# The router of two expert layers worked out tile by tile inside the attention loops, with a fixed region of rows per expert

## The chip, the cores and the metric

One core of a Trainium2 chip runs the whole program. The metric is the time of one execution on the device in microseconds. TensorE multiplies, VectorE (DVE) and ScalarE (ACT) work elementwise, GpSimd (POOL) takes powers and issues the indirect transfers, SyncE (SP) issues most of the others.

## The reference, cut to what matters

2048 tokens (64 batches of 32) of 256 values pass through two layers. Each layer is a cross attention, a self attention and a mixture of experts, each on the layer-normalised `x` and added to it. The router picks the best two experts per token:

```
x = x + _L0_xattn_ref(ln(x), ctx, ctx, ...)
x = x + _L0_attn_ref(ln(x), ...)
x = x + _L0_ffn_ref(ln(x), ...)      # 12 experts, 256 -> 2*768 -> 256, top 2, and a shared MLP
x = x + _L1_xattn_ref(ln(x), ctx, ...)
x = x + _L1_attn_ref(ln(x), ...)
x = x + _L1_ffn_ref(ln(x), ...)      # 8 experts, 256 -> 2*512 -> 256, top 2, then Wf
# router 0: logits = (xf @ Wr + br) / 1.5; top 2; softmax over the two
# router 1: softmax(X @ Wg + bg); top 2 of it, with its values as weights
```

## The kernel before, in words

The tokens are 16 tiles of 128 (`NT`). The four attentions are k = 0 to 3, the two routers and expert stages m = 0 and 1. Every engine runs its own program in order and they meet in counting semaphores; all order is written by hand. `attention_pair` interleaves the steps of attentions 0 and 1 (and of 2 and 3) where one ends and the next begins. A step `st` works on several tiles at once: the normalisation of tile st+1 (`tf`), projections of tile st (`ta`), scores of st-1 (`tb`), softmax and weighted sum of st-2 (`tv`), residual of st-3 (`to`). In attention 1 the residual is added straight from the weighted sum. The values go through DRAM each step: SP writes `VS` to `v_rows`, waits for it to land, and issues four reads into `VB`.

The router m works behind attention 2m+1. `router_norm` and `route_step` take statistics, normalise, transpose and multiply tile after tile (`LG`); `route` then decides for all 16 tiles at once with some 45 dependent VectorE operations, ends in a table with the expert of each slot of 128 rows (`slot_e`) and in `pos`, the row of each token and choice in the packed, sorted array `sorted_rows`. Then POOL issues 32 indirect scatters (L515), SP reads tile after tile from it (`XS`, L413), and the experts' results are gathered by the same `pos` (L499). In layer 0 a shared MLP runs before the experts (`shared_group`, four groups of four tiles), beside the scatters. The padding rows are zeroed ahead: ACT's queue issues one such write in every step of attentions 0 and 1 (`zero_sorted_rows`, L555).

Of the kernel before, what the change touches and what calls it, by code (L numbers as in the profile page):

```python
# [40 lines left out]
TAU = 1.5  # L41


def constants():
# [17 lines left out]
    slots = np.broadcast_to(np.arange(M0_TILES, dtype=np.float32), (P, M0_TILES))  # L62
    cols = [("ident", ident), ("row_mask", row_mask), ("causal", causal),
            ("before", before), ("cos", cos), ("sin", sin), ("row0", row0), ("tril", experts.reshape(P, -1)),
            ("ranks", ranks), ("slots", slots)]
# [12 lines left out]
    "stat": ATTN, "mv": ATTN, "var": ATTN, "rstd": ATTN, "xn": ATTN, "xt_ps": ATTN, "xt_sb": ATTN,  # L78
# [9 lines left out]
NORM_TILES = ((0, 4), (4, NT))  # L88
# [3 lines left out]
def build(nc, a, out):  # L92
    ctx = ExitStack()
    with ctx:
# [10 lines left out]
        sorted_rows = [nc.dram_tensor(f"sorted_rows{m}", (n * P, D), F32).ap() for m, n in enumerate((M0_TILES, M1_TILES))]  # L105
# [41 lines left out]
        rstd_all = sb("rstd_all", [P, NT])  # L147
        top8 = sb("top8", [P, 8])
# [18 lines left out]
        LG = sb("LG", [P, NT, E0])  # L167
# [3 lines left out]
        pos = sb("pos", [P, 2, NT], I32)  # L171
        slot_e = sb("slot_e", [1, M0_TILES], I32)
        zeros = sb("zeros", [P, D])
# [23 lines left out]
        pt_flat, pr_flat = PT[:].rearrange("p a g n -> p (a g n)"), PR[:].rearrange("p a n -> p (a n)")  # L197

        def scratch(buf, at, n, e):
            return buf[:, at:at + n * e].rearrange("p (n e) -> p n e", e=e)  # L200

        RA, RB, RO = (scratch(pt_flat, i * NT * E0, NT, E0) for i in range(3))
        RX = scratch(pt_flat, 3 * NT * E0, E0, E0)
        RE = scratch(pr_flat, 0, M0_TILES, E0)
        RM = sb("RM", [P, 2, NT, E0])
        RC = sb("RC", [P, NT, E0])
        r16 = [sb(f"r16_{i}", [P, NT]) for i in range(4)]
        re_ = [sb(f"re_{i}", [P, E0]) for i in range(3)]
# [10 lines left out]
        bank = [*low, pair[:, 0, :], pair[:, 1, :], *high]  # L219

# [21 lines left out]
        def wait_dma(eng, name, k, t):  # L242
            need(eng, s[name][t % 2], dma_count(name, k, t))

        s_load = [new_sem(f"s_load{i}") for i in range(3)]
# [9 lines left out]
        MSEM = ["stat", "mv", "var", "rstd", "xn", "xt_ps", "xt_sb", "xna", "xta", "lg_ps", "lg_sb", "gate", "gate_e", "onehot", "rank_ps",  # L255
                "pos", "scat", "xs", "w1", "w2", "b2", "t_ps", "t_sb", "g_ps", "a_ps", "gate_sb", "u", "hid", "y_ps", "y_sb",
# [36 lines left out]
        def attention_pair(eng, k, body):  # L293


            for st in range(-3 if k == 2 else -1, NT - 1):
                body(k, st)
            for i in range(-1, 3):
                body(k, NT + i)
                body(k + 1, i)  # L300
            for st in range(3, NT + 3):
                body(k + 1, st)

# [30 lines left out]
        def _(sp):  # L334
# [46 lines left out]

            def load_if_new(e, held, dst, table, sem):
# [12 lines left out]
            def expert_step(m, at):  # L395
# [14 lines left out]
                if live(st + 2, mid, n):  # L410
                    n_rows = n_rows if live(st + 1, mid, n) else st + 1
                    need(sp, q["t_ps"], n_rows)
                    sp.dma_start(XS[:, u, :], sorted_rows[m].rearrange("(n p) d -> p n d", p=P)[:, one(row_tile(at, 2, n)), :]  # L413
# [11 lines left out]

            def experts(m):
# [21 lines left out]
        def _(pool):  # L448
# [12 lines left out]
            def attention_step(k, st):  # L461
                tf, tc, ta, tb, tv, to = tiles_of(k, st)
                tm = st + 1
                if k == 2 and live(tm):
# [3 lines left out]
                        in_offset=bass.IndirectOffsetOnAxis(ap=row[:, tm % 2:tm % 2 + 1], axis=0)).then_inc(s["mem"][tm % 2], 16)  # L468
                if live(tf):
                    root("var", "rstd", s, n_before("var", k), tf, tf % 2)  # L470
                if k == 0 and st == 0:
# [59 lines left out]
        def _(act):  # L531
# [229 lines left out]
            def moe(m):  # L761
                q = ms[m]
                token_steps(act, lambda at: route_step(m, at), -1)
                if m == 0:
                    weight_loads()
# [732 lines left out]
```

## Time and profile before

| what | value |
|---|---|
| time, median of 3 runs | 1363.23 us (1362.2 to 1366.15) |
| the profiled execution | 1365.95 us, span 1364.1 us |
| granted TensorE clock, mean | 0.899 of full speed |
| TensorE busy | 1133.4 us (83%) |
| DVE, ACT, POOL busy | 560.0, 476.1, 236.0 us |

The span is the time from the first to the last instruction of the execution that was profiled, the time is that of the whole execution. Busy times are sums over stages with different limits, so the rows further down are read stage by stage.

### The profile page before, as it was taken

To read this page: it belongs to the slowest core of one execution; us is meant where nothing else is said; L and a number is where in the kernel's file an instruction comes from. 1 tells how busy PE (TensorE), PEld (TensorE's weight loads), DVE (VectorE), ACT (ScalarE), POOL (GpSimd) and SP (SyncE) were. 2 spreads that over 40 slices of the span, in tenths; PEclk is the share of its full clock that TensorE was granted. 3 is DMA by queue.
4 is the path that set the end of the run, shared out by engine and by line. 5 is a ranking of instruction groups with operands and counts; after the bars stand their busy time and mean duration, and the time that the engine had idled before them with its cause. 6 is when DMAs were issued, how large, how long until landed. Compare 5 with 4: busy or idle time off the path is not lost.

```text
span 1364.1 us, 31424 instructions
## 1 busy us (share of the span) xinstructions
PE 1133.4 (83%) x10880; PEld 952.7 (70%) x10880; DVE 560.0 (41%) x1677; ACT 476.1 (35%) x1335; POOL 236.0 (17%) x269
## 2 busy tenths in 40 slices
PE   3997665799999999999985888799860399999966
PEld 3886444555899999999973666466550399999954
DVE  3785443522222222222223766487643022222233
ACT  2665553311222222222212444365530144444411
POOL 2111230170000000000003442123106300000034
PEclk9998876699999999999996899899955699999977
DMA  6553650330345116431344654011102454234333
GB/s 194 133 123 88 155 128 20 96 125 8 124 143 166 46 46 225 149 121 48 113 140 146 207 183 136 19 43 44 34 0 100 142 161 146 85 116 121 110 92 116
DMA packets 118566, 149.74 MB, mean 110 GB/s; under 512 B 49872, under 2 KB 104272, under 8 KB 113616
## 3 DMA queue, kind: packets, MB, share of 16 engines
q1 hardware_dynamic: 97200, 114.82, 28.0%
q10 hardware_dynamic: 14368, 14.87, 4.3%
q0 software_dynamic: 6912, 18.88, 4.3%
q8 instruction: 57, 0.93, 0.3%
q14 instruction: 29, 0.24, 0.1%
HBM read 109.19 MB, written 39.33 MB: 109 GB/s over the span
## 4 chain that ended last, share of the span: by engine, by line
PE 65%; DMA 11%; issue 7%; DVE 6%; POOL 6%; SPq 3%; ACT 2%; ACTq 0%; DVEq 0%; POOLq 0%
PE ps L1393 13%; PE pq L1393 6%; PE pk L1393 6%; PE po L1402 6%; PE pp L1402 6%; DMA GY<-expert_rows,pos 5%; PE pq L1172 4%; PE px L1158 3%; POOL sorted_rows L515 2%; DMA W<-in_W 2%; PE py L1172 2%; PE px L1172 2%; PE po L1306 2%; DMA v_rows<-VS 2%; POOL GY L499 2%
## 5 line engine op out<-in xcount | busy, mean ns | idle before, releaser
L1094 DVE SCALAR_TENSOR_TENSOR HB<-ps,W,GS 128x128 f32<-128x128 f32 x424 | 129.2, 346 | 326.5 <-PE ps L1393 326.5
L1393 PE MATMUL ps<-XT,W 128*128 128x128 f32 x1696 | 225.7, 276 | 0.0
L1393 PEld LDWEIGHTS ps<-XT,W 128*128 128x128 f32 x1696 | 208.1, 193 | 0.0
L559 ACT COPY XT<-px 128x256 f32<-128x256 f32 x180 | 67.2, 373 | 360.2 <-PE px L1158 355.2
L499 POOL DMA_INDIRECT GY<-expert_rows,pos x64 | 61.4, 960 | 666.5 <-DMA expert_rows<-YS 644.7
L1393 PE MATMUL pq<-XT,W 128*128 128x128 f32 x848 | 114.2, 278 | 4.0 <-DMA W<-in_W 4.0
L1158 PE MATMUL px<-cst,XN 128*128 128x128 f32 x224 | 59.1, 356 | 67.4 <-DVE XN L973 14.7
L1393 PE MATMUL pk<-XT,W 128*128 128x128 f32 x848 | 112.7, 276 | 2.1 <-DMA W<-in_W 2.1
L1393 PEld LDWEIGHTS pq<-XT,W 128*128 128x128 f32 x848 | 104.9, 194 | 5.0 <-issue 4.9
L746 ACT ACTIVATE GS<-pk,W 128x128 f32<-128x128 f32 x212 | 66.4, 364 | 113.3 <-PE pk L1393 113.3
L1393 PEld LDWEIGHTS pk<-XT,W 128*128 128x128 f32 x848 | 103.9, 193 | 2.4 <-DMA W<-in_W 2.3
L746 ACT ACTIVATE GS<-pq,W 128x128 f32<-128x128 f32 x212 | 66.4, 364 | 93.9 <-PE pq L1393 93.9
L1402 PE MATMUL pp<-W,HB 128*128 128x256 f32 x424 | 98.5, 379 | 0.0
L1402 PE MATMUL po<-W,HB 128*128 128x256 f32 x424 | 98.5, 379 | 0.0
L1158 PEld LDWEIGHTS px<-cst,XN 128*128 128x128 f32 x224 | 32.0, 177 | 80.7 <-issue 31.2
L1402 PEld LDWEIGHTS po<-W,HB 128*128 128x128 f32 x424 | 77.5, 190 | 8.9
L1402 PEld LDWEIGHTS pp<-W,HB 128*128 128x128 f32 x424 | 77.4, 190 | 8.8
L459 POOL TENSOR_TENSOR rstd<-var,minus_half 128x1 f32<-128x1 f32 x64 | 40.3, 630 | 249.2 <-DVE var L817 249.2
L515 POOL DMA_INDIRECT sorted_rows<-XNA,pos x64 | 66.0, 1031 | 85.8 <-DVE pos L1061 66.9
L1158 PE MATMUL px<-cst,XS 128*128 128x128 f32 x168 | 32.7, 277 | 55.1 <-DMA XS<-sorted_rows 54.0
L1306 PE MATMUL po<-VB,PT 128*32 128x68 f32 (+1 forms) x2048 | 46.0, 233 | 36.2 <-issue 28.0
L1306 PEld LDWEIGHTS po<-VB,PT 128*32 128x32 f32 x2048 | 36.5, 114 | 55.0 <-issue 35.1
(186 smaller groups left out, 1724.8 us busy)
## 6 DMA issues: line engine op xcount, KB each, us to landing
W<-in_W SPq DMA_DIRECT2D x12, 1542.0 KB, 7.2
CXT<-in_ctxT SPq DMA_DIRECT2D x16, 1028.0 KB, 5.4
XS<-sorted_rows SPq DMA_DIRECT2D x84, 128.0 KB, 2.0
b<-in_b SPq DMA_DIRECT2D x84, 128.0 KB, 3.1
expert_rows<-YS SPq DMA_DIRECT2D x84, 128.0 KB, 2.6
W<-in_W SPq DMA_DIRECT2D x9, 1028.0 KB, 5.6
W<-in_W SPq DMA_DIRECT2D x12, 768.0 KB, 5.9
v_rows<-VS SPq DMA_DIRECT2D x48, 136.0 KB, 2.1
```

The source lines that it names most:

```text
L459: nc.gpsimd.tensor_tensor(rstd[:, par, :], var[:, par, :], minus_half[:], ALU.pow).then_inc(sems[sem_out], 1)
L499: nc.gpsimd.indirect_dma_start(out=GY[:, t % 2, c, :], out_offset=None, in_=expert_rows[m], in_offset=bass.IndirectOffsetOnAxis(ap=pos[:, ...
L515: nc.gpsimd.indirect_dma_start(out=sorted_rows[m], out_offset=bass.IndirectOffsetOnAxis(ap=pos[:, c, t:t + 1], axis=0), in_=XNA[:, t, :], ...
L559: return nc.scalar.copy(out_, in_)
L746: last = nc.scalar.activation(GS[:, par, i, :], bank[1 + par][:, i * P:(i + 1) * P], ACT.Gelu if m == 0 else ACT.Identity, bias=bias)
L1094: last = nc.vector.scalar_tensor_tensor(out=HB[:, u, 2 * r + i, :], in0=bank[3 + par][:, i * P:(i + 1) * P], scalar=bias, in1=GS[:, par, i ...
L1158: last = nc.tensor.transpose(dst[:, c * P:(c + 1) * P], src[:, c * P:(c + 1) * P], ident)
L1172: last = mm(dst, src[:, c, :], w[:, c, 0:n], start=(c == 0), stop=(c == C2 - 1))
L1306: last = mm(bank[6][32 * b:32 * b + 32, g * 4 * width:(g + 1) * 4 * width], PT[:, u, g, 32 * b:32 * b + 32], VB[:, u, b, :, at:at + width] ...
L1393: last = mm(bank[bk][:, i * P:(i + 1) * P], W1[:, u, col:col + P], XT[:, u, c, :], start=(c == 0), stop=(c == 1))
L1402: last = mm(dst, HB[:, 1 - u, j, :], W2[:, 1 - u, j * D:(j + 1) * D], start=(j == 0), stop=(j == 2 * R - 1))
```

## The change

Each expert gets a fixed region of `sorted_rows` of CAP = 17 tiles. A token's row is then known as soon as its group of tiles is decided; it needs no total over all tiles. The decisions are taken in groups of tiles: two of 8 in layer 0, five (4, 4, 4, 2, 2) in layer 1. Running sums per expert (`RP`) carry the counts from group to group. In layer 0 statistics, normalisation, transposes and logits run inside attention 1 and the decisions inside the first two groups of the shared MLP. In layer 1 all of it runs inside attention 3, three to six steps behind a tile's residual, and the scatters of tiles 0 to 7 are issued in the loop. A table `slot_row` says where a slot's 128 rows lie, `packed` keeps the packed rows for the gather. No row is zeroed ahead except a spare region; instead SP clears 128 rows behind each expert's last row (`clear_pads`) when the counts are known. ACT takes over the normalisation in attention 3, SP the loads of the second layer's attention weights, and SP's expert loop and the shared MLP's loop are written out.

```diff
+CAP = NT + 1
+GROUPS = (((0, 8), (8, 16)), ((0, 4), (4, 8), (8, 12), (12, 14), (14, 16)))
...
-            for st in range(3, NT + 3):
+            for st in range(3, NT + 3 if k == 2 else NT + 2):
                 body(k + 1, st)
...
+            def clear_pads(m):
+                for e in range(MOE[m]["E"]):
+                    at = sp.value_load(pad_at[0:1, e:e + 1], min_val=0, max_val=CAP * MOE[m]["E"] * P - P)
+                    sp.dma_start(sorted_rows[m][bass.ds(at, P), :], zeros[:]).then_inc(ms[m]["pad"], 16)
...
             def experts(m):
+                if m == 0:
+                    weight_loads()
                 q, n = ms[m], MOE[m]["n"]
-                sp.wait_ge(q["pos"], 3)
+                sp.wait_ge(q["table"], 2)
                 load_if_new(expert(m, 0), None, W1[:, 0, 0:MOE[m]["W1"].shape[2]], MOE[m]["W1"], q["w1"][0])
+                clear_pads(m)
+                sp.wait_ge(q["pad"], 16 * MOE[m]["E"])
+                sp.wait_ge(s_zero_rows, 32)
                 sp.wait_ge(q["scat"], 32 * NT)
-                row_steps(sp, n, -2, lambda at: expert_step(m, at))
+                alone(lambda at: expert_step(m, at), *range(-2, n + 1))
...
+            def scatter_due(st):
+                if 0 <= st - 11 < 8:
+                    scatter_tile(1, st - 11)
...
-                pool.wait_ge(q["xna"], NT)
-                pool.wait_ge(s_zero_rows, 32 * NT)
-                for c in range(2):
-                    pool.wait_ge(q["pos"], c + 1)
-                    for t in range(NT):
-                        nc.gpsimd.indirect_dma_start(
-                            out=sorted_rows[m], out_offset=bass.IndirectOffsetOnAxis(ap=pos[:, c, t:t + 1], axis=0),
-                            in_=XNA[:, t, :], in_offset=None).then_inc(q["scat"], 16)
+                for t in range(0 if m == 0 else 8, NT):
+                    scatter_tile(m, t)
...
-                if k < 2 and live(ta):
-                    zero_sorted_rows(k, ta)
+                if k == 0 and st == 5:
+                    zero_spare_rows()
...
+                for g in range(len(GROUPS[1])):
+                    at = st - GROUPS[1][g][1] - 3
+                    if at == 0:
+                        route_logits(1, g)
+                    if at == 1:
+                        route_first(1, g)
+                    if at == 2:
+                        route_second(1, g)
+                        route_onehot(1, g)
+                    if at == 3:
+                        route_positions(1, g)
...
                 elif k == 1:
-                    order = (transpose_x, transpose_probs, score, weigh_v)
+                    order = (transpose_x, route_lg, transpose_probs, score, weigh_v, route_t)
...
-                    order = (transpose_x, transpose_qk, project_out, project_qk, transpose_probs, project_v, weigh_v, score,
-                             transpose_out)
+                    order = (transpose_x, transpose_qk, project_out, route_t, project_qk, transpose_probs, project_v, weigh_v,
+                             route_rank, route_lg, score, transpose_out)
...
             def shared_group(g, first):
                 pe.wait_ge(ms[0]["xta"], 4 * g + 4)
+                if first:
+                    wait(pe, "prob", 1, NT)
+                    wait(pe, "pt_sb", 1, NT)
+                    wait(pe, "res", 1, NT)
+                    pe.wait_ge(s_load[3], 16)
...
+                    if first and j == 0:
+                        route_logits(0, NT - 3)
+                        route_transpose(0, NT - 2)
```

TensorE in attention 1, one step before: transposes of `XN` and of the probabilities (`PR`), the causal mask, the scores, the weighted sum.

```order
L1158 MATMUL px<-cst,XN 128x128 [waits s_kb,s_xt_sb,s_xn]
...
L1237 MATMUL pp<-cst,PR 128x128 [waits s_pt_sb,s_prob]
...
L1193 MATMUL ps<-causal_bf,ident_bf 128x256 [waits s_prob,s_kb]
...
L1202 MATMUL ps<-keys,QK 32x128 [waits s_kb1]
...
L1306 MATMUL po<-VB,PT 32x64 [waits s_res,s_vb0,s_pt_sb]
```

The same step in the change (the line numbers are those of the changed file):

```order
L1432 MATMUL px<-cst,XN 128x128 [waits s_kb,s_xt_sb,s_xn]
...
L1446 MATMUL pq<-Wr,CXT 128x12 [waits m0_lg_sb,m0_xta]
...
L1513 MATMUL pp<-cst,PR 128x128 [waits s_pt_sb,s_prob]
...
L1467 MATMUL ps<-causal_bf,ident_bf 128x256 [waits s_prob,s_kb]
...
L1476 MATMUL ps<-keys,QK 32x128 [waits s_kb1]
...
L1582 MATMUL po<-VB,PT 32x64 [waits s_res,s_vb0,s_pt_sb]
...
L1432 MATMUL pq<-cst,XNA 128x128 [waits m0_lg_sb,m0_xta,m0_xna]
```

The router's logits stand behind the transposes of `XN`, and the transposes of its normalised tile (`XNA`) behind the weighted sum.

VectorE in attention 3, one step before, from softmax to the output:

```order
L844 TENSOR_REDUCE mx<-ps 128x16 [waits s_sc_ps]
L847 TENSOR_TENSOR PR<-ps,mx 128x512 [waits s_pt_ps,s_mx]
L813 BN_STATS stats<-X 128x6 [waits s_res]
L809 COPY hold<-hold 128x1 [waits s_stat]
L815 BN_AGGR mv<-stats 128x2
L817 TENSOR_SCALAR var<-mv 128x1 [waits s_mv]
L874 TENSOR_TENSOR X<-X,py 128x256 [waits s_y_ps]
...
L881 BN_STATS stats_all<-X 128x6
L821 TENSOR_SCALAR XN<-X,mv,rstd 128x256 [waits s_rstd,s_xt_ps]
L889 TENSOR_TENSOR RT<-pq,cst 128x512 [waits s_rot,s_qk_ps]
...
L924 TENSOR_TENSOR OS<-po,rc 128x256 [waits s_rc]
```

In the change, the end of such a step in which a group's second choice is made, up to the next softmax:

```order
L1099 TENSOR_TENSOR OS<-po,rc 128x256 [waits s_rc]
L1146 SCALAR_TENSOR_TENSOR shift_all<-mv_all,rstd_all 128x1 [waits m1_rstd]
L1189 TENSOR_TENSOR LG<-pp,br 128x8 [waits m1_lg_ps]
L1219 SCALAR_TENSOR_TENSOR RQ<-RM,VAL 128x4x8
L1175 TENSOR_REDUCE tops<-RQ 128x4 [waits s_route_step]
...
L1179 TENSOR_TENSOR RM<-RK,r_0 128x4x8 [waits s_route_step]
...
L1227 TENSOR_TENSOR RC<-RM 128x4x8
L1229 TENSOR_TENSOR RP<-RP,RC 128x8 [waits s_route_step] x4
L945 TENSOR_REDUCE mx<-ps 128x16 [waits s_sc_ps]
```

Between `OS` and the next `mx` there now stand the router's bias and one part of a decision.

SyncE between attention 3 and the experts before:

```order
L375 DMA VB<-v_rows 32x4x68 x3
L380 TENSOR_LOAD slot_e [waits m1_pos]
...
L385 DMA W<-in_W_1 128x2056
L413 DMA XS<-sorted_rows 128x256 [waits m1_scat]
```

And in the change, of whose eight clearings one is shown:

```order
L410 DMA VB<-v_rows 32x4x68 x3
L415 TENSOR_LOAD slot_e [waits m1_table]
...
L430 DMA W<-in_W_1 128x2056
...
L424 TENSOR_LOAD pad_at
...
L425 DMA sorted_rows<-zeros 128x256
...
L419 TENSOR_LOAD slot_row [waits m1_scat,s_zero_rows,m1_pad]
...
L458 DMA XS<-sorted_rows 128x256
```

The clearings stand between the first weight load and the first read of a tile, and each read has a register load of its own ahead of it.

## Rows read from the trace of the kernel before

**Rows 1.** The page's first line.

```profile
span 1364.1 us, 31424 instructions
```

**Rows 2.** Windows: length, busy of PE, PEld, DVE, ACT, POOL, clock, DMA share, GB/s.

```profile
121.00:217.00 96.00, 57.31 (x1270) 41.39 (x1270) 42.63 (x120) 44.50 (x119) 24.25 (x31) 0.77 0.48 115
...
356.00:711.00 355.00, 354.97 (x2673) 338.98 (x2671) 96.89 (x301) 96.10 (x299) 0.00 (x0) 1.00 0.37 116
...
846.00:985.00 139.00, 125.22 (x1724) 84.06 (x1722) 93.54 (x248) 73.10 (x184) 30.15 (x33) 0.96 0.16 36
985.00:1031.00 46.00, 25.47 (x106) 20.67 (x106) 23.60 (x107) 12.79 (x35) 4.48 (x4) 0.54 0.00 0
1031.00:1079.00 48.00, 0.84 (x3) 0.47 (x4) 4.20 (x1) 0.37 (x1) 33.84 (x31) 0.50 0.33 115
1079.00:1307.00 228.00, 224.04 (x1678) 212.76 (x1677) 65.31 (x199) 93.25 (x279) 0.00 (x0) 0.99 0.41 125
```

**Rows 3.** The chain that ended last, around the first router (start, us, what).

```profile
216.01 0.43 DVE X L916
...
258.06 3.37 PE ps L1355 x4
...
346.72 0.23 PE px L1158 x2
```

**Rows 4.** Timeline of the second router (start, us, engine, line, operation).

```profile
987.18 0.42 DVE L874 TENSOR_TENSOR X<-X,py 128x256 f32<-128x256 f32 x1 [2.12 <-PE py L1172]
...
1029.44 0.17 DVE L1061 CAST pos<-r 128x16 int32<-128x16 f32 x1
...
1030.79 4.41 DVE L1135 TENSOR_TENSOR X<-X,bf 128x4096 f32<-128x4096 f32 x1
1030.97 5.07 POOL L515 DMA_INDIRECT sorted_rows<-XNA,pos  x1 [0.30 <-issue]
...
1036.35 0.96 POOL L515 DMA_INDIRECT sorted_rows<-XNA,pos  x1 [0.30 <-issue]
```

**Rows 5.** The chain from the last scatter to the experts.

```profile
1073.03 2.42 DMA sorted_rows<-XNA,pos
...
1075.46 2.10 DMA XS<-sorted_rows
...
1077.61 0.70 PE px L1158 x2
```

**Rows 6.** Attention 1: waits, transfers, first residual, issues; last row: transfer of attention 3.

```profile
SPq L375 <- DMA v_rows<-VS: 37.3, 16, 7.1
...
sorted_rows<-zeros ACTq DMA_DIRECT2D x16, 320.0 KB, 3.6
...
v_rows<-VS SPq DMA_DIRECT2D x16, 136.0 KB, 2.6
...
141.84 0.41 DVE L916 TENSOR_TENSOR X<-X,po 128x256 f32<-128x256 f32 x1
...
198.92 1.73 SPq L375 DMA_DIRECT2D VB<-v_rows  x4
...
v_rows<-VS SPq DMA_DIRECT2D x16, 136.0 KB, 1.8
```

**Rows 7.** Timeline: a step of attention 3, and two operations of the router.

```profile
922.43 0.44 PE L1158 MATMUL py<-cst,OS 128*128 128x128 f32 x2
...
928.94 0.44 PE L1158 MATMUL py<-cst,OS 128*128 128x128 f32 x2
...
1014.68 0.93 PEld L1172 LDWEIGHTS pq<-Wr,XT 128*128 128x128 f32 x4 [0.41 <-issue]
...
1026.63 0.22 DVE L1053 TENSOR_REDUCE re<-PT 128x8 f32<-128x64 f32 x1
```

**Rows 8.** Two lines' instructions: durations in ns, least, median, most.

```profile
L380 SPq TENSOR_LOAD <-slot_e x330: 261/268/752, 266.7 to 1297.0; - x165
...
L499 POOL DMA_INDIRECT GY<-expert_rows,pos x64: 941/957/987, 714.0 to 1353.7; - x64
```

More of the change, by code:

```diff
@@ L87 @@
 PER = {"ctx": 16, "cxt": 16, "vd": 16, "vb": 64, "mem": 16}
-NORM_TILES = ((0, 4), (4, NT))
 LOOP_FROM = 4
@@ L729, in shared_group @@
                                          bias=bs1[:, 4 + j:5 + j]).then_inc(sh["gate"], 1)
+                    if first and j < 2:
+                        move_route_t(0, NT - 2 + j)
             def expert_step(m, at):
@@ new lines, in route_second, with route_onehot @@
+            def route_second(m, g):
+                t0, t1, n, E = group(m, g)
+                V, rest = VAL[:, 0:n, 0:E], RQ[:, 0, 0:n, 0:E]
+                then(nc.vector.scalar_tensor_tensor(out=rest, in0=RM[:, 0, t0:t1, 0:E], scalar=NEG, in1=V, op0=ALU.mult, op1=ALU.add))
+                pick(m, rest, 1, t0, n)
+            def route_onehot(m, g):
+                t0, t1, n, E = group(m, g)
+                if g == 0:
+                    nc.vector.memset(RP[:, 0, :], 0.0)
+                then(nc.vector.tensor_tensor(RC[:, 0:n, 0:E], RM[:, 0, t0:t1, 0:E], RM[:, 1, t0:t1, 0:E], ALU.add))
+                for i in range(n):
+                    ins = nc.vector.tensor_tensor(RP[:, t0 + i + 1, 0:E], RP[:, t0 + i, 0:E], RC[:, i, 0:E], ALU.add)
+                    if i < n - 1:
+                        then(ins)
+                ins.then_inc(ms[m]["onehot"], 1)
@@ new lines, in route_positions @@
+            def route_positions(m, g):
+                t0, t1, n, E = group(m, g)
+                q, O = ms[m], RO[:, 0:n, 0:E]
+                dve.wait_ge(q["rank_ps"], g + 1)
+                then(nc.vector.tensor_tensor(O, tiles_by_expert(ROUTE_RANK[m], m, n),
+                                             const("ebase")[:, 0:E].unsqueeze(1).to_broadcast([P, n, E]), ALU.add))
+                for c in range(2):
+                    ins = nc.vector.tensor_tensor(RQ[:, c, 0:n, 0:E], RM[:, c, t0:t1, 0:E], O, ALU.mult)
+                then(ins)
+                for c in range(2):
+                    ins = nc.vector.tensor_reduce(posf[:, c, t0:t1], RQ[:, c, 0:n, 0:E], AX.X, ALU.add)
+                then(ins)
+                nc.vector.tensor_copy(pos[:, :, t0:t1], posf[:, :, t0:t1]).then_inc(q["pos"], 1)
@@ new lines, in route_logits @@
+            def route_logits(m, t):
+                if live(t):
+                    q, E = ms[m], MOE[m]["E"]
+                    pe.wait_ge(q["xta"], t + 1)
+                    need(pe, q["lg_sb"], t)
+                    if m == 0 and t == 0:
+                        pe.wait_ge(s_load[2], 16 * (len(MLP_LOADS) - 1))
+                    if m == 1:
+                        wait(pe, "pt_sb", 3, min(t + 3, NT))
+                    project_rows(ROUTE_LG[m], Wr[m], XTA[:, :, span(t, P)], E).then_inc(q["lg_ps"], 1)
@@ new lines, in route_ranks @@
+            def route_ranks(m, g):
+                q, E = ms[m], MOE[m]["E"]
+                t0, t1 = GROUPS[m][g]
+                n = t1 - t0
+                dst = tiles_by_expert(ROUTE_RANK[m], m, n)
+                pe.wait_ge(q["onehot"], g + 1)
+                need(pe, q["pos"], g)
+                mm(dst, const("before"), RC[:, 0:n, 0:E], start=True, stop=False)
+                last = mm(dst, ones_sq[:], RP[:, t0:t1, 0:E], start=False, stop=True)
+                if t1 == NT:
+                    last = mm(ROUTE_CNT[m], ones_sq[:], RP[:, NT, 0:E], start=True, stop=True)
+                last.then_inc(q["rank_ps"], 1)
```

597 lines of the change are left out of this document (396 added, 201 removed).

## The prediction

> **What bounds the kernel now.** The span is 1364.1 us of one core [rows 1]; this execution took 1365.95 us. I first cut the span into stages with the table of windows [rows 2]. In both expert stages TensorE is busy all the time (354.97 of 355 us, 224.04 of 228 us); nothing in the change makes that arithmetic less, so about 583 us stay. What stands out are the stretches in which TensorE is not busy and nothing else is either: the second router, 985 to 1031, at a granted clock of 0.54, and 1031 to 1079, where TensorE works 0.84 of 48 us and POOL is the one engine that runs. Attention 1 (121 to 217) is half idle too: TensorE 57.31 of 96 us, DVE 42.63, ACT 44.50, POOL 24.25, clock 0.77. Attention 3 (846 to 985) is the opposite: TensorE 125.22 of 139 us.
>
> Then the chain gives the ends of the routers. First router: the last residual of attention 1 ends at 216.44, the shared MLP's first matmul starts at 258.06, and the first expert tile's transposes at 346.72 [rows 3]. So 41.6 us are router alone and 88.7 us shared MLP; the scatters of this router already run beside the MLP. Second router: last residual of attention 3 starts at 987.18, so it is done at 987.6; the last `pos` is cast at 1029.44; then come 32 scatters, which POOL issues every 1.265 us (from 1036.35 to the last at 1073.03 are 29 of them), one of them stretched to 5.07 us beside VectorE's 4.41 us addition of `bf` [rows 4, 5]. The last lands after 2.42 us, the tile read takes 2.10, and the first transposes start at 1077.61 [rows 5]: 90.0 us from residual to expert.
>
> **First router.** All of its per-tile work moves into attention 1 except tiles 13 to 15. The shared MLP may start as soon as the last attention output has been added. Removed: 41.6 us. Added inside the MLP's first two groups: three logit products and two pairs of transposes. Four weight loads for such a product take 0.93 us at the slow clock [rows 7], so at most 1 us each, 0.5 at full clock; with the transposes 2 to 4 us. Two ranking products per group: some 0.5 us, twice. VectorE gets 6 to 9 small dependent operations behind each of the four products of the first MLP. The nearest row for one such operation is 0.22 us plus a wait [rows 7], so 1.5 to 2.2 us against TensorE's pace of some 3.4 us (88.7 us is four groups of about 22, each with four of these). That fits, except in group 0, where VectorE must wait for the logits of tile 14 and 15 before it frees `SH`: I take one stall of 2.5 us. In sum +7.5 (bounds +3 and +15). Pads, table and scatters of this router (32 x 1.265 = 40 us, from about 22 us into the MLP) end well before its 96 us; cover gone, the excess would come on top. Net: **-34 us**. The gate's exponential moves behind the experts, under the write and gather of rows: nothing.
>
> **Attentions 0 and 1.** The 32 zeroing writes (320 KB each in attention 1, 3.6 us to land [rows 6]) go, and with them an issue on ACT's queue per step. What does attention 1 wait for? SyncE waits 37.3 us in it for `v_rows` to land; its median is 2.6 us there and 1.8 in attention 3, where nothing is zeroed [rows 6]. TensorE's waits before the weighted sum are for this chain. Per step SyncE needs 1.8 + 1.73 for four issues + some 0.3 = 3.8 us, against 4.95 measured (the first of 16 residuals is at 141.84, the last at 216.01 [rows 3, 6]). In its place comes the circle over TensorE and VectorE: VectorE's step now has 11 operations, by their kind 3.6 us, TensorE's 3 us at full clock with the new transposes and logits (6 at half). I take 4.3 us: 12 pure steps x 0.65 = 8, and 2 us for the steps shared with attention 0 and for attention 0, which is bound by TensorE. Bounds: 4.0 us per step (-14 in all) and no gain or +8 if the clock stays low as now. **-10 us.**
>
> **Attention 3.** TensorE's step is 6.51 us (922.43 to 928.94) [rows 7] and has no hole. Added: two transposes 0.25 us (0.23 for a pair at full clock [rows 3]) and the logits 0.5: 0.75 per step over 12 steps, 9 us; nothing covers it. VectorE was busy 93.54 of 139 us [rows 2]; it loses `XN` to ACT and two holds, gets five operations of one column or 8 columns, and in most steps one part of a decision: 2 operations, 8, 11 (second choice and running sums) or 6, at 0.2 us each: up to 2.3 us. It stands ahead of the next softmax, where I count 0.6 us (score comes 0.5 later than before) + 1.4 us of slack until TensorE wants the exponential: only the part of 11 operations sticks out, 3 us in all. In the last three steps the chain runs from softmax to softmax without slack, and 1.75 plus 2 x 0.8 us lie in it: about 3. ACT (73.10 of 139) gets three passes per step and stays under TensorE. POOL (30.15 of 139) gets a second power and, in 8 steps, two scatters of 1.265 us behind the rotation's sum; it has been idle there. SyncE's queue gets nothing. Range of the term 9 to 30; I take **+14 us**.
>
> **Second router.** From the last residual R: statistics, power, shift, normalisation, transposes, copy, logits about 5 us, in which VectorE also finishes groups 2 and 3. Then VectorE is the chain: the last two groups have about 45 dependent operations of 0.2 us and two turns through TensorE; last `pos` at R+16. Table, about 13 operations, the four long ones 0.5: R+19.6. SyncE then loads W1 and clears 8 pads; each is a register load (0.268 us and its arithmetic [rows 8]) and an issue of 0.43: 0.7 to 1.0 us, last issued at R+28, landed at R+30.7. Meanwhile POOL: tiles 8 to 11 are scattered when their group is decided, the last two pairs after R+16, the end about R+24, and one or two of them behind the same 4.4 us addition as now [rows 4]: landed at R+30. Both waits end together. Behind them SyncE has register load, read 2.1: first transposes at R+33.7 (bounds 26 and 42), where they were at R+90: **-56 us**.
>
> **Experts.** The order of loads is kept; a register load now stands between the wait and each tile read, ahead of W1: 0.5 us in those steps of the second stage that wait for weights: **+2 us**.
>
> **Sum.** -34 - 10 + 14 - 56 + 2 = -84: 1365.95 becomes 1282. The profiled execution is 2.7 us above the median of 1363.23, so **1279 us**. A difference under 0.3% (4 us) cannot be told from none.
>
> **One rule against the change.** Scatters now run beside VectorE's dense work. The rows: the one scatter beside the 4.41 us addition took 5.07 us [rows 4], yet 64 gathers, half of them beside a VectorE at 60% in attention 2, took 941 to 987 ns [rows 8]. The Trainium skill (SBUF — State Buffer, Who interferes with whom) says that a VectorE operation in a two-port mode, or with two SBUF inputs against a GpSimd operation that reads SBUF, holds a shared port and the other blocks fully; it infers that `tensor_tensor` does not hold up descriptor writing. By this, the addition should have cost nothing; the measured row decides that it does. With such a lock as the general case the sum would be that of the third rival.
>
> **Rivals.**
> - VectorE takes over attention 3: parts of decisions do not fit the slack, since its queue is in order and `rope` and `shift` follow. If each of 14 parts costs its 1.6 us in full, +23 instead of +3: 1300 us. For it: 93.54 + 30 of about 150 us is over 80% busy. Against: holes before `qk` and the weighted sum. Chance 0.16.
> - Better than forecast: attention 1 at 4.0 us, stalls in the MLP nil, tail at R+27: -4 -4 -7: 1264. Chance 0.15.
> - POOL waits for VectorE in attention 3, 0.7 us per scatter: 8 steps x 1.4, late rotation: +11: 1290. Chance 0.07.
> - The decisions come too late and most scatters still follow attention: up to 20 x 1.265 us more: 1305. The code issues tiles 0 to 7 in the loop, so only a late `pos` could do it. Chance 0.03.
> - Slower: attention 3 gets holes between the products and TensorE falls to 1.2 GHz, as it has in the router (0.54) and partly in attention 1 (0.77) [rows 2]. A step of 7.3 us becomes about 12.7: 16 steps x 5.4 = +86, which eats the gain; it decides if attention 1 stays slow as well. Attention 3 stood at 0.96 and gets more products. Chance 0.01.
>
> **Numbers.** Forecast 0.58 with 1268 to 1292. Range for 8 in 10: 1260 to 1302. Faster 0.98, same 0.01, slower 0.01.
>
> **What would show it.** Right: shared MLP begins under 3 us after the last attention output; attention 1's steps of 4.0 to 4.5 us; attention 3's of 7.2 to 7.6 with TensorE without holes; from last residual to first expert transposes 28 to 38 us, with pads and scatters ending within 3 us of each other. Wrong: VectorE over 90% in attention 3 with TensorE waiting on softmax; a clock below 0.8 there; `v_rows` still landing after 2.6 us.

## The result: 54 us faster, where 84 were forecast

Measured: 1310.93 us, median of 4 runs (1303.15 to 1316.17), against 1364.69 us (1362.2 to 1366.35, 4 runs) for the kernel before (one run more than in the table of its profile); ratio 0.9608 [0.9583, 0.9632]. The forecast was 1279 us with a range to 1302. The profiled execution took 1309.27 us:

```profile
span 1307.5 us, 31315 instructions
```

The same cuts as in [rows 2], now of the kernel after (length, busy time of PE, PEld, DVE, ACT, POOL, granted clock, DMA share, GB/s):

```profile
111.00:236.00 125.00, 94.38 (x1551) 68.90 (x1550) 61.29 (x206) 56.69 (x155) 32.21 (x50) 0.69 0.26 67
236.00:331.00 95.00, 90.05 (x286) 52.65 (x286) 43.12 (x133) 13.44 (x21) 32.41 (x34) 0.97 0.24 81
826.00:985.00 159.00, 142.54 (x1913) 98.13 (x1911) 110.45 (x366) 93.75 (x240) 52.55 (x63) 0.96 0.18 44
985.00:1021.00 36.00, 7.09 (x28) 5.57 (x26) 19.71 (x86) 3.33 (x7) 21.46 (x19) 0.50 0.40 131
```

The second router is down to a third of what it was, the first router's own stretch is gone (the shared MLP's matmuls fill 236 to 331), attention 3 is longer as forecast. The first row is the surprise: attention 1 got longer, at a lower granted clock. From its first to its last residual, the kernel before and, under it, the kernel after:

```profile
142.00:216.00 74.00, 43.56 (x1042) 32.10 (x1042) 31.29 (x88) 34.23 (x94) 20.15 (x25) 0.78 0.52 127
149.00:235.00 86.00, 64.43 (x1126) 47.16 (x1120) 40.86 (x151) 37.97 (x107) 24.76 (x39) 0.66 0.30 78
```

The residuals of both attentions in the kernel after (count, least, median, most ns, first and last start):

```profile
L975 DVE TENSOR_TENSOR X<-X,py x39: 409/420/423, 101.1 to 985.0; 128x256 f32<-128x256 f32 x39
L1091 DVE TENSOR_TENSOR X<-X,po x16: 389/421/422, 149.2 to 235.2; 128x256 f32<-128x256 f32 x16
```

Attention 1's last residual ends at 235.6, where it ended at 216.4 [rows 3]; attention 3's ends at 985.4. Read from one mark to the next, in spans of the profiled executions:

| stretch | before | after | change | forecast |
|---|---|---|---|---|
| start to last residual of attention 1 | 216.4 | 235.6 | **+19.2** | -10 |
| from there to the first expert tile's transposes | 130.3 | 94.9 | -35.4 | -34 |
| first experts, attentions 2 and 3 | 640.9 | 654.9 | +14.0 | +14, and part of the +2 |
| last residual to the second experts' first transposes | 90.0 | 34.3 | -55.7 | -56 |
| second experts and the end | 286.5 | 287.8 | +1.3 | the rest of the +2 |
| sum | 1364.1 | 1307.5 | -56.6 | -84 |

The first term is off by 29 us and holds the whole miss; all others together are off by 2, the other way. Of the 29 us, 20 lie between the first and the last residual of attention 1 (86.0 us, forecast 66, before 74.2) and 9 ahead of it.

**What attention 1 waits for now.** The waits of TensorE and of SyncE from 131 to 236 (us in all, times, longest):

```profile
PE pq L1432 <- DVE LG L1189: 10.1, 13, 0.8
PE pq L1446 <- ACT CXT L631: 9.0, 13, 0.7
```

```profile
SPq L251 <- PE po L1582: 39.8, 11, 4.8
SPq L410 <- DMA v_rows<-VS: 9.1, 5, 4.2
```

SyncE's wait for `v_rows` fell from 37.3 to 9.1 us, as forecast; instead it waits 39.8 us for TensorE. In 13 of the steps TensorE waits twice for the router: its transposes (L1432) for VectorE to take the previous tile's logits, its logit product (L1446) for ScalarE's copy of those transposes. The timeline has one step after the other; the clock is low in the first and high in the second (only rows of the circle are shown):

```profile
199.95 0.42 DVE L1091 TENSOR_TENSOR X<-X,po 128x256 f32<-128x256 f32 x1 [2.37 <-PE po L1582]
200.35 0.16 DVE L1189 TENSOR_TENSOR LG<-pq,br 128x12 f32<-128x12 f32 x1
200.66 0.66 PE L1432 MATMUL pq<-cst,XNA 128*128 128x128 f32 x2 [0.78 <-DVE LG L1189]
201.78 0.37 ACT L631 COPY QK<-px 128x256 f32<-128x256 f32 x1 [2.21 <-PE px L1432]
202.05 0.38 ACT L631 COPY CXT<-pq 128x256 f32<-128x256 f32 x1
202.48 1.03 PE L1446 MATMUL pq<-Wr,CXT 128*128 128x12 f32 x4 [0.74 <-ACT CXT L631]
205.84 1.08 PE L1582 MATMUL po<-VB,PT 128*32 128x64 f32 x32
206.99 0.42 DVE L1091 TENSOR_TENSOR X<-X,po 128x256 f32<-128x256 f32 x1 [2.37 <-PE po L1582]
...
210.91 0.66 PE L1582 MATMUL po<-VB,PT 128*32 128x64 f32 x32
211.64 0.42 DVE L1091 TENSOR_TENSOR X<-X,po 128x256 f32<-128x256 f32 x1 [0.43 <-PE po L1582]
```

It is a closed circle: weighted sum, residual and logits on VectorE, router's transposes, `px`'s transposes, two copies on ScalarE, logit product, probabilities, scores, weighted sum. At full clock once around is 4.65 us (206.99 to 211.64), at half clock 7.04 (199.95 to 206.99). The mean over 15 steps is (235.2 - 149.2)/15 = 5.73, where it was 4.95. The link that closes it stands in the code: logits and transposes of the first router share one PSUM bank, so `route_transpose` waits for `lg_sb`. The Trainium skill (PSUM — Partial Sum Buffer, PSUM bank collisions raise a hardware error) says why: TensorE may not write a bank, within the same 32 partitions, while VectorE or ScalarE reads it. No run here shows that; a second bank avoids the wait, and is tried below.

**What attention 0 waits for.** Its last residual starts at 126.2 and not 122.0. The timeline at 49 us, with the two zeroing writes of the spare rows (2.5 MB) that replace the small ones:

```profile
49.01 1.90 ACTq L628 DMA_DIRECT2D sorted_rows<-zeros  x2
...
55.15 1.21 SPq L390 DMA_DIRECT2D CT<-in_ctx  x1
...
61.15 2.08 PE L1439 MATMUL pk<-CT,first_w 128*128 128x128 f32 x8 [5.11 <-DMA CT<-in_ctx]
```

The context tile whose load SyncE issues at 55.15 is there for TensorE only at 61.15, 6 us later, beside these writes. I had counted the removed writes and not their replacement.

**Second router.** Rows of the tail in the kernel after:

```profile
1000.97 0.17 DVE L1247 CAST pos<-posf 128x4 int32<-128x4 f32 x1
...
1006.73 8.75 SPq L425 DMA_DIRECT2D sorted_rows<-zeros  x8
1006.77 4.43 DVE L1407 TENSOR_TENSOR X<-X,bf 128x4096 f32<-128x4096 f32 x1
1007.79 4.24 POOL L573 DMA_INDIRECT sorted_rows<-XNA,pos  x1 [0.30 <-issue]
1012.34 0.96 POOL L573 DMA_INDIRECT sorted_rows<-XNA,pos  x1 [0.30 <-issue]
1017.58 4.22 SPq L458 DMA_DIRECT2D XS<-sorted_rows  x3
1019.72 0.69 PE L1432 MATMUL px<-cst,XS 128*128 128x128 f32 x2 [19.57 <-DMA XS<-sorted_rows]
```

From R = 985.4: last `pos` at R+15.7 (forecast 16), last write behind the rows issued until R+30 (28), first transposes at R+34.3 (33.7). One scatter again is stretched beside the 4.4 us addition.

### The profile page after: what moved, and what is told of

Same layout as the page of the kernel before. It is cut to its first block, busy times and chain, and to the rows that moved or that the text cites. A ratio compares the mean times of both kernels' runs of the same rounds, so it can differ in the third digit from the quotient of the medians.

```text
span 1307.5 us, 31315 instructions
## 1 busy us (share of the span) xinstructions
PE 1135.0 (87%) x10904; PEld 948.1 (73%) x10904; DVE 567.1 (43%) x1808; ACT 471.7 (36%) x1322; POOL 244.2 (19%) x297
## 4 chain that ended last, share of the span: by engine, by line
PE 68%; DMA 12%; DVE 7%; issue 5%; POOL 3%; SPq 3%; ACT 2%; DVEq 0%; POOLq 0%
PE ps L1721 13%; PE pq L1721 7%; PE pk L1721 7%; PE po L1730 6%; PE pp L1730 6%; DMA GY<-expert_rows,packed 6%; PE pq L1446 4%; DMA W<-in_W 3%; PE po L1582 3%; PE ps L1476 2%; PE py L1446 2%; PE px L1432 2%; PE pp L1513 2%; PE px L1446 2%; POOL GY L587 2%
## 5 line engine op out<-in xcount | busy, mean ns | idle before, releaser
L587 POOL DMA_INDIRECT GY<-expert_rows,packed x64 | 61.6, 962 | 654.5 <-DMA expert_rows<-YS 633.1
L631 ACT COPY XT<-px 128x256 f32<-128x256 f32 x148 | 55.0, 372 | 278.8 <-PE px L1432 276.2
L846 ACT ACTIVATE GS<-pk,W 128x128 f32<-128x128 f32 x212 | 66.2, 363 | 112.6 <-PE pk L1721 112.6
L846 ACT ACTIVATE GS<-pq,W 128x128 f32<-128x128 f32 x212 | 66.2, 363 | 93.2 <-PE pq L1721 93.2
L517 POOL TENSOR_TENSOR rstd<-var,minus_half 128x1 f32<-128x1 f32 x64 | 36.3, 567 | 241.2 <-DVE var L918 139.7
L1432 PE MATMUL px<-cst,XN 128*128 128x128 f32 x160 | 37.8, 325 | 48.4 <-DVE XN L1373 12.6
L1432 PEld LDWEIGHTS px<-cst,XN 128*128 128x128 f32 x160 | 23.2, 166 | 58.3 <-issue 21.1
L1582 PEld LDWEIGHTS po<-VB,PT 128*32 128x32 f32 x2048 | 38.5, 121 | 28.0 <-ACT PT L631 22.1
L1582 PE MATMUL po<-VB,PT 128*32 128x68 f32 (+1 forms) x2048 | 48.9, 243 | 8.3 <-ACT PT L631 6.5
L1513 PE MATMUL pp<-cst,PR 128*128 128x128 f32 x256 | 45.7, 308 | 11.0 <-ACT PR L676 11.0
```

The source lines that it names most:

```text
L517: nc.gpsimd.tensor_tensor(rstd[:, par, :], var[:, par, :], minus_half[:], ALU.pow).then_inc(sems[sem_out], 1)
L587: nc.gpsimd.indirect_dma_start(out=GY[:, t % 2, c, :], out_offset=None, in_=expert_rows[m], in_offset=bass.IndirectOffsetOnAxis(ap=packed[ ...
L631: return nc.scalar.copy(out_, in_)
L846: last = nc.scalar.activation(GS[:, par, i, :], bank[1 + par][:, i * P:(i + 1) * P], ACT.Gelu if m == 0 else ACT.Identity, bias=bias)
L1432: last = nc.tensor.transpose(dst[:, c * P:(c + 1) * P], src[:, c * P:(c + 1) * P], ident)
L1513: last = nc.tensor.transpose(bank[5][:, g * P:(g + 1) * P], PR[:, tv % 2, at:at + P], ident)
```

## The experiments

The ratios of e1, e2, e3 and e5 are to 7 runs of before (median 1367.61 us), those of e6 to e9 to 11 (1365.94), those of e10 to e12 to 11 others (1366.46). "First" and "last" are starts of attention 1's first and last residual.

### Opening the circle: e1_bank, e2_order, e3_both

e1_bank gives the logits a bank of their own and drops the wait:

```diff
-ROUTE_LG = (bank[1][:, 256:256 + E0], ...
+ROUTE_LG = (bank[7][:, 0:E0], ...
 # route_transpose
-need(pe, q["lg_sb"], t)
+if m == 1: need(pe, q["lg_sb"], t)
 # route_logits, m == 0 and t == 0
+wait(pe, "res", 0, NT)
```

e2_order leaves the waits and puts other work in front of the product that waits for ScalarE; e3_both has both edits:

```diff
-order = (transpose_x, route_lg, transpose_probs, score, weigh_v, route_t)
+order = (transpose_x, transpose_probs, score, route_lg, weigh_v, route_t)
```

> The changed kernel, but the logits of router 0 are written to another bank of PSUM (that of the attention output, free then), and the transposes of its tiles no longer wait for VectorE to have read the last logits. Theory A (attention 1 is a circle over TensorE and VectorE, closed by that wait): the 0.78 us wait ahead of the router's transposes goes in each of 13 steps, step from 4.65 to about 3.9 us at full clock and 7.04 to 6.3 at half; with no change of clock -9 us, with a higher clock up to -20. Rival B (the circle is over SyncE's write and reads, or over VectorE's own work): the wait moves elsewhere, under 3 us gained.

> The changed kernel, but in attention 1 the router's logits stand behind the scores instead of ahead of the transposes of the probabilities; all waits stay. Theory A's second half: the 0.74 us for which TensorE waits for ACT's copy of the transposed tile goes, -9 us or more. Rival B: nothing. Rival C (only the granted clock matters, and it is set by chance): no difference beyond the spread of the changed kernel's own runs, 1303 to 1316 us.

> Both edits together. Theory A: TensorE has no wait of 0.7 us left in a step of attention 1, the clock rises from 0.6 to above 0.8 and a step takes 3.8 to 4.4 us against 5.73 on average: -20 to -28 us, about 1286 us. Rival B: 1305 to 1311 us. If the clock stays at half without the two waits, a step is about 5.6 us and the gain is 10 us at most beyond noise.

| kernel | time, us | ratio | first | last | per step |
|---|---|---|---|---|---|
| after | 1310.93 | 0.9608 [0.9583, 0.9632] | 149.2 | 235.2 | 5.73 |
| e1_bank | 1286.69 | 0.9400 [0.9377, 0.9422] | 149.2 | 212.4 | 4.21 |
| e2_order | 1288.82 | 0.9405 [0.9371, 0.9438] | 150.6 | 216.8 | 4.41 |
| e3_both | 1284.07 | 0.9393 [0.9374, 0.9412] | 150.4 | 213.4 | 4.20 |

e1_bank, from 150 to 213:

```profile
150.00:213.00 63.00, 48.19 (x1118) 34.84 (x1116) 43.51 (x154) 37.57 (x107) 26.40 (x40) 0.93 0.33 84
```

Either edit alone gives back 22 to 24 us, and both together no more that could be measured: each breaks the same circle. The gain of e1_bank is larger than the 9 to 20 us expected of it, since the clock rose with it: to 0.93 between the residuals, where it was 0.66. A step of 4.2 us is what I forecast (4.3). So the estimate was right for a kernel whose two parts of the router do not wait for each other; this kernel's did.

### Is it the waits or the clock: e11_filled_waits

The kernel after with unused products ahead of the two waiting ones (the limits on the step and one wait are left out here):

```diff
+def fill():
+    for c in range(2): mm(bank[7][:, c * P:(c + 1) * P], ident, ident, start=True, stop=True)
 def route_t():
+    if k == 1: fill()
 def route_lg():
+    if k == 1: fill()
```

> The kernel after itself, its waits and its bank as they are, with two more 128x128 transposes of a constant (0.56 us at full clock) on TensorE in each of attention 1's two places where it waits for the router (ahead of the router's transposes and ahead of its logits); the results go to a free part of PSUM and are not used. It tells the granted clock's share of the miss from the waits' share. If most of attention 1's 5.73 us a step comes from the half clock (0.69 mean), then the filled waits keep the clock up, a step takes about 4.8 us, and the time falls by 10 to 15 us, to about 1297. If the clock stays at half whatever fills the waits, the fillers cost up to 1.1 us more a step and the time rises by up to 15 us, to 1325. If the waits are most of it, nothing changes by more than 5 us.

Measured: 1295.4 us (four runs from 1282 to 1299), ratio 0.9451 [0.9407, 0.9494]; first and last residual at 150.7 and 216.9, 4.41 us a step. The stretch 150 to 220, and TensorE's rows of one step (L1609 are the fillers):

```profile
150.00:220.00 70.00, 61.80 (x1267) 48.25 (x1260) 43.08 (x162) 40.20 (x112) 25.91 (x41) 1.00 0.37 96
```

```profile
194.53 0.71 PE L1609 MATMUL py<-cst 128*128 128x128 f32 x4
195.38 0.41 PE L1433 MATMUL pq<-cst,XNA 128*128 128x128 f32 x2
...
195.85 0.61 PE L1609 MATMUL py<-cst 128*128 128x128 f32 x4
196.75 0.62 PE L1447 MATMUL pq<-Wr,CXT 128*128 128x12 f32 x4 [0.29 <-ACT CXT L631]
...
199.18 0.71 PE L1609 MATMUL py<-cst 128*128 128x128 f32 x4
```

Useless products in the holes made the kernel 15.5 us faster. The circle is untouched (194.53 to 199.18 is its 4.65 us), but the granted clock stays at 1.00, that is 2.4 GHz, and no step takes 7.04. From first to last residual it is 86.0 us in after, 66.2 here and 63.2 in e1_bank: of the 22.8 us between after and e1_bank, 19.8 come back with the clock alone and only 3.0 with the waits themselves. The fall of the clock is itself a consequence of the waits: e1_bank removes both. These are single executions, and those of e11 differ by up to 16 us. The Trainium skill (TensorE: Matmul & The Clock Gate, A second HAM failure mode: psum-queue depth-cycling) describes the same: short idle times between groups of matmuls that cycle through PSUM make the clock swing between its two levels, and the loss comes from that. This trace agrees: two holes of 0.5 to 0.8 us a step, clock 0.66, and 1.00 once they are filled.

### The price of the zeroing writes: e5_before_zero_later, e6_spare_moved

e5 is the kernel before, with attention 1's sixteen writes issued by ScalarE after attention 1:

```diff
-if k < 2 and live(ta): zero_sorted_rows(k, ta)
+if k == 0 and live(ta): zero_sorted_rows(k, ta)
 # ScalarE, ahead of the shared MLP
+for t in range(NT): zero_sorted_rows(1, t)
```

> The kernel before, but the 16 zeroing writes that ran in attention 1 are issued after it, ahead of the shared MLP. Theory of the prediction: the writes held up v_rows, a step of attention 1 goes from 4.95 to 4.0 to 4.3 us: -8 to -14 us. Rival: the writes cost little, the chain of one write, its landing and four reads is what it is: 0 to -3 us, which would say that this term of the forecast was empty as well.

Measured: 1379.94 us, ratio 1.0087 [1.0057, 1.0117]: 0.9% slower, clear of the noise, where 8 to 14 us less were expected. Its residuals in attention 1, and ScalarE's queue behind it:

```profile
L918 DVE TENSOR_TENSOR X<-X,po x16: 407/422/423, 142.4 to 208.1; 128x256 f32<-128x256 f32 x16
```

```profile
245.31 25.04 ACTq L555 DMA_DIRECT2D sorted_rows<-zeros  x16
```

and one of the waits from 208 to 300:

```profile
DVE r L1029 <- ACT r L771: 23.4, 1, 23.4
```

The steps took (208.1 - 142.4)/15 = 4.38 us, just over the 4.0 to 4.3 expected, and `v_rows` landed after 2.0 us (median), where it was 2.6: the writes did cost attention 1 8 us. But issued in a row, sixteen of them hold ScalarE's queue 25.04 us (1.57 each; the weight loads just ahead take 0.34 to 0.65), and VectorE's router waits 23.4 us for ScalarE. As a gain the experiment failed; as a price of the term it served.

e6 is e3_both with the spare rows' two writes moved from attention 0 to the start of the shared MLP:

```diff
-if k == 0 and st == 5: zero_spare_rows()
 # ScalarE, moe(0)
+zero_spare_rows()
```

> The kernel of e3_both (own PSUM bank for router 1's logits, probabilities transposed ahead of them), and ScalarE writes the zeros of the spare rows (two transfers, 2.5 MB) at the start of the shared MLP and not in attention 0. My theory: these two writes cost attention 0's start about 4 us (its first shared step was 4.2 us later than before), so the last residual of attention 1 comes 4 us sooner, at about 209.5 us, and the time is about 1280, ratio 0.936. Rival A: the 4.2 us belong to something else (the first weight loads, the earlier start of other transfers), and the residual stays at 213.5. Rival B: the writes cost the shared MLP or the first scatters as much as they cost attention 0, and the time stays at 1284.

Measured: 1279.7 us, ratio 0.9376 [0.9357, 0.9395]. Attention 0's last residual starts at 122.3 (e3_both 128.2, after 126.2, before 122.0), attention 1's last at 207.5, 5.9 us sooner than in e3_both. All kernels with these two writes in attention 0 have its last residual at 126.2 to 128.2, the four without at 119.9 to 122.3. So the 4.2 us of after are these writes, and beside the shared MLP they cost nothing that shows (92.1 us to the first expert's transposes in both kernels). That puts attention 1's end at 207.9, within 1.5 us of the forecast (216.4 - 10).

### Attention 3: e8_tail_scatters, e12_double_transposes

e8 is e3_both without scatters beside attention 3; e12 is e3_both with the second router's transposes done twice (the expectations call the two routers 1 and 2):

```diff
-if k == 3: scatter_due(st)
-for t in range(0 if m == 0 else 8, NT): scatter_tile(m, t)
+for t in range(NT): scatter_tile(m, t)
```

```diff
+if m == 1: transpose_tile(ROUTE_T[m], XNA[:, t, :])
 transpose_tile(ROUTE_T[m], XNA[:, t, :]).then_inc(q["xt_ps"], 1)
```

> The kernel of e3_both, but all sixteen tiles of router 2 are scattered after attention 3, none beside it; statistics, logits and decisions stay in attention 3's steps. My theory: attention 3's steps are bound by TensorE with the router's matmuls in them (66.8 of 70 us busy), so they stay at 7.0 to 7.2 us; POOL has 16 scatters of about 1.04 us more behind the last step, so from the last residual to the second experts' first transposes it is about 50 us and not 36, and the time is 1298, ratio 0.949. Rival: the scatters lengthen attention 3's steps (POOL's queue delays the rotated queries, or their descriptors meet VectorE), then the steps fall towards 6.5 us, that gives back up to 5 us of the 14, and the time is 1293 or less.

> The kernel of e3_both with router 2's two transposes in each step of attention 3 done twice. My theory: attention 3 is bound by TensorE (106.2 of 112 us busy), and its 16 us over before are the router's matmuls in a full engine; so two more transposes (0.55 us at full clock) lengthen the shared steps by 0.5 to 0.6 us and attention 3 by 8 to 10 us: time about 1293. Rival: its steps are bound by VectorE or by a circle with slack on TensorE, then the time stays at 1284 to 1287.

The second router's statistics, one a tile, in e3_both, e8 and e12 in this order (first and last start):

```profile
L1131 DVE BATCH_NORM_STATS2 stats_all<-X x16: 416/417/418, 848.0 to 960.1; 128x6 f32<-128x256 f32 x16
```

```profile
L1129 DVE BATCH_NORM_STATS2 stats_all<-X x16: 416/417/420, 854.4 to 967.1; 128x6 f32<-128x256 f32 x16
```

```profile
L1131 DVE BATCH_NORM_STATS2 stats_all<-X x16: 416/417/419, 852.3 to 967.8; 128x6 f32<-128x256 f32 x16
```

e8 took 1305.57 us, ratio 0.955 [0.9525, 0.9574], 8 us more than expected. Fifteen steps take 112.7 us with no scatter and 112.1 with sixteen: the scatters cost attention 3 nothing. (Kernels with the same code in attention 3 differ by 3 us here, from 109.4 to 112.5, nearly all of it in the last two steps, which ran at a clock of 0.53 in e3_both and 0.89 in after; the thirteen steps ahead of them take 95.1 us in e3_both and 94.9 in e8.) Behind the last residual it is 49.6 us to the first transposes (967.0 to 1016.66), where e3_both has 34.6: they are worth 15 us. (The expectations of e7 and e8 put this stretch at 36.0 us; by the marks used here it is 34.3 in after.) The time differs by 21.5; 7 us lie ahead of the last residual, most of it between the first experts and attention 3, a stretch with the same code, which took 542.1 us in e3_both, 545.5 in after and 546.9 in e8: executions differ by that much there.

e12 took 1289.07 us, ratio 0.9435 [0.9403, 0.9467]: 5 us over e3_both, with intervals that overlap. One step of TensorE, from one `pq` product to the next, with the router's transposes ahead of the second, in e3_both and under it in e12:

```profile
860.73 1.88 PE L1446 MATMUL pq<-Wqk,XT 128*128 128x512 f32 x4
...
867.70 0.38 PE L1432 MATMUL pp<-cst,XNA 128*128 128x128 f32 x2
867.91 1.88 PE L1446 MATMUL pq<-Wqk,XT 128*128 128x512 f32 x4
```

```profile
865.45 1.88 PE L1446 MATMUL pq<-Wqk,XT 128*128 128x512 f32 x4
...
872.41 0.60 PE L1432 MATMUL pp<-cst,XNA 128*128 128x128 f32 x4
872.85 1.88 PE L1446 MATMUL pq<-Wqk,XT 128*128 128x512 f32 x4
```

The step grew from 7.18 to 7.40 us, by 0.22, and that is what the second pair takes (0.60 for four against 0.38 for two). So my theory holds for these steps, TensorE has no slack in them; but the pair costs 0.22 us and not the 0.55 that the expectation took, so only some 3 us were to be had. The growth of 3.4 us over fifteen steps (115.5 against 112.1) is half in the last two steps, where executions differ by that much anyway.

That also settles most of attention 3's own term. Its fifteen steps take 95.2 us before and 109.5 in after, +14.3. TensorE's plain step went from 6.51 to 7.18 us, over twelve steps 8 us (forecast 9). Once in each of two groups of four a TensorE step takes 8.47 us: the ranking products stand in it, and TensorE waits 0.5 us for a softmax that stands behind a decision in VectorE's queue; that is 2.6 us (forecast 3). The last two steps take 3.6 us more than before (forecast about 3).

### The second router's end: e7, e9, e10, e10b

e7 is e3_both with the writes behind the experts' last rows started right after their places are known, half of them on ScalarE's queue; e9 is e6 and e7 together:

```diff
-sp.wait_ge(q["table"], 2)
-load_if_new(expert(m, 0), ...)
+sp.wait_ge(q["table"], 1)
 clear_pads(m)        # for m == 1 now only experts 0 to 3
+sp.wait_ge(q["table"], 2)
+load_if_new(expert(m, 0), ...)
 # ScalarE, m == 1
+act.wait_ge(q["table"], 1)
+for e in range(4, E1):
+    at = act.value_load(pad_at[0:1, e:e + 1], ...)
+    act.dma_start(sorted_rows[m][bass.ds(at, P), :], zeros[:]).then_inc(q["pad"], 16)
```

> The kernel of e3_both, and router 2's eight writes of zeros behind each expert's last row start as soon as the table of their places is written (before the table of tiles), four on SP's queue and four on ScalarE's; for router 1 they are only started earlier. My theory: in the kernel after, SP's eight writes, each some 1.15 us to issue, end last before the tiles' first loads (last issued at 1015.15, landed 1016.9, while the last scatter was issued at 1012.3 and lands at about 1014.4), so the 36.0 us from the last residual to the second experts' first transposes fall to about 33.5, and the time by 2.5 us. Rival: the scatters and what follows them end last by themselves and the 36.0 us stay.

> The edits of e6_spare_moved and e7_pads_split together, on the kernel of e3_both. If both theories hold and the terms add: about 6.5 us under e3_both, 1277.5, ratio 0.934. If neither holds: 1284, ratio 0.939.

e10 and e10b add to e9 and to e6 that the addition of `bf` comes after the scatters:

```diff
-dve.wait_ge(q["xna"], NT)
+dve.wait_ge(q["scat"], 32 * NT)
 nc.vector.tensor_tensor(X[:], X[:], bf[:]..., ALU.add)
```

> The kernel of e9_spare_and_pads, and VectorE's addition of bf to all of X waits until the 32 scatters of router 2 have landed. In every kernel of the study so far one scatter that runs beside this addition took 4.1 to 4.4 us and the others 0.96; since e7 and e9 started the writes behind the last rows earlier, the last scatter ends last before the tiles' first loads. My theory: the addition holds POOL's writing of the scatter's descriptors; without it all scatters take 0.96 to 1.06 us, the 32.7 us from the last residual to the first transposes become 29.5, and the time is 3 us under e9, about 1272. Rival: the long scatter comes from something else (the writes of zeros, the queue), then one scatter stays at 4 us wherever the addition stands. Second rival: the addition now delays the experts' first gate products on VectorE and gives the 3 us back.

> The same with the writes behind the last rows where the kernel after has them, all eight on SP's queue behind the table. My theory: the last scatter is issued 3 us sooner, but SP's writes end last here (issued until 29.8 us behind the last residual), so the 34.6 us of e6_spare_moved stay and the time is that of e6, 1279.7. Rival: the scatters were the later of the two, then it is 3 us less.

| kernel | time, us | ratio | residual to transposes |
|---|---|---|---|
| e3_both | 1284.07 | 0.9393 [0.9374, 0.9412] | 34.6 |
| e6_spare_moved | 1279.7 | 0.9376 [0.9357, 0.9395] | 34.6 |
| e7_pads_split | 1281.7 | 0.9378 [0.9361, 0.9396] | 32.6 |
| e9_spare_and_pads | 1274.81 | 0.9350 [0.9321, 0.9380] | 32.7 |
| e10_bf_late | 1276.29 | 0.9338 [0.9309, 0.9366] | 31.1 |
| e10b_bf_late_no_pads | 1277.12 | 0.9347 [0.9329, 0.9366] | 34.2 |

Rows of the tail of e9_spare_and_pads, and under them of e10_bf_late:

```profile
970.85 4.05 SPq L425 DMA_DIRECT2D sorted_rows<-zeros  x4
971.17 4.47 ACTq L877 DMA_DIRECT2D sorted_rows<-zeros  x4
975.62 4.42 DVE L1411 TENSOR_TENSOR X<-X,bf 128x4096 f32<-128x4096 f32 x1
976.64 4.24 POOL L574 DMA_INDIRECT sorted_rows<-XNA,pos  x1 [0.30 <-issue]
```

```profile
975.63 0.96 POOL L574 DMA_INDIRECT sorted_rows<-XNA,pos  x1 [0.30 <-issue]
981.43 4.43 DVE L1410 TENSOR_TENSOR X<-X,bf 128x4096 f32<-128x4096 f32 x1 [6.97 <-DMA sorted_rows<-XNA,pos]
```

In the profiles the earlier writes give 2.0 us and the moved addition 1.6 more (3.2 were expected), but the addition only where the writes are out of the way (34.2 against 34.6 in e10b): two chains that end together pay only when both are shortened. In the times, e7 and e9 are under e3 and e6 by 2.4 and 4.9 us, e10 does not differ from e9 (3 us less were expected), and e10b is 2.6 us under e6, where none was expected; the intervals overlap for each single step. What is certain is that e9 and e10 beat the kernel after, by some 35 us, and before by 6.5%. They also pass the forecast of 1279 us, without proof that each of their parts counts.

## Why the prediction was wrong, point by point

- **Attentions 0 and 1, -10 us: the step that failed, +19 measured.** "In its place comes the circle over TensorE and VectorE ... I take 4.3 us." It took 5.73. The work per engine was counted right (4.2 us with a second bank), SyncE's wait fell as said and the removed writes were worth 8 us (e5). But I added up what each engine does and did not walk the waits, and so put them at nothing: the router's transposes wait for the previous logits, since both live in one bank, and the logit product stands in TensorE's queue ahead of the probabilities and waits for ScalarE's second copy. That closes a circle of 4.65 us at full clock (e1, e2). The wait on `lg_sb` was in the code that I had before me.
- **Its bound was wrong too.** "no gain or +8 if the clock stays low as now" had the clock stay, not fall. Between the residuals it fell from 0.78 to 0.66, as TensorE got two more holes in each step; some 20 us are that (e11), against 3 for the holes themselves. My rival with the 1.2 GHz had the right mechanism in the wrong place: attention 3 (0.96) instead of attention 1, which already stood half idle.
- **The zeroing's replacement, 4 us (6 in e3_both), was left out** (e6). It went into attention 0, which I had called bound by TensorE. A further 2 to 3 us arose in the steps that attentions 0 and 1 share (23.0 us from one's last residual to the other's first, before 19.8, e6 22.1); no run isolates them.
- **First router, -34: right** (-35.4), the MLP starts 1 us behind the last residual; its added work came with it to 6.2 us of the 7.5.
- **Attention 3, +14: right, in size and in its parts.** Attentions 2 and 3 together took +16.3 (692.5 to 985.4 against 711.0 to 987.6), attention 3's fifteen steps +14.3, in the three parts named (9 + 3 + 3, which is 15 as written and not 14). The plain steps of 7.2 us are those forecast; one in four, with a decision in it, takes 8.5. POOL as the bound is excluded by e8. VectorE taking over did not happen: it was busy 110 of 159 us, and its decisions held up TensorE for 0.5 us in one step of a group.
- **Second router, -56: right** (-55.7), and SyncE's writes (last one issued at 1015.5) and the scatters (last one issued at 1013.3) end within 3 us of each other, as said.
- **Experts, +2: about -1**, inside what executions differ by.
- **The rule weighed.** The row decided against it, and e10 confirms the row: of 64 scatters in each kernel one takes 4.1 to 5.1 us when the addition runs beside it, and none over 1.35 us when it does not. The long one ends 0.8 us behind the addition, in before, after and e12. The Trainium skill (SBUF — State Buffer, Who interferes with whom) infers that `tensor_tensor` does not hold up descriptor writing. The same section has an operation with two SBUF inputs contend with a GpSimd instruction that reads SBUF, and the scatter reads `pos` there; no run separates the two, but the addition did hold up a scatter. As a general lock it did not arise: beside attention 3 the scatters stayed at 0.96 to 1.06 us.

## What to carry to other kernels

When work is woven into a loop, walk each new wait once around the loop, over all engines and PSUM banks, before adding up busy times; two pieces in one bank wait for each other even if neither is long. Where TensorE has holes in each step, a further one can cost more through the granted clock than by its own length (here 20 us against 3): give the new work its own bank and put it behind work that is ready. And price what replaces a removed transfer, not only what is removed.

## What the hardware showed beyond the forecast

- Filling TensorE's holes with unused products (some 1.3 us of each 4.65 us step) raised the granted clock between attention 1's residuals from 0.66 to 1.00 and shortened the kernel by 15.5 us.
- Beside two writes of 1.5 and 1.0 MB on ScalarE's queue, a load of 128 KB on SyncE's queue took 6 us; with the writes moved, attention 0 ended 6 us sooner.
- Sixteen writes of 320 KB in a row kept the issuing queue 25 us, 1.57 us each.
- An addition over 128x4096 with both inputs in SBUF (4.4 us) made the one scatter beside it take 4.1 to 5.1 us on GpSimd in place of 0.96.
